# The experts' output layer with the activations as the stationary operand

**Profile.** One profiled execution on the slowest core, in us unless ns is written; L12 is line 12 of the kernel. 1 busy time (PEld: TensorE's weight loads), 2 busy tenths in 40 slices (PEclk: granted clock), 3 DMA queues, 4 the chain that ended last, 5 costly groups with the idle time before them and its releaser, 6 DMA issues. The chain is left out here.

```text
span 2351.1 us, 33300 instructions
## 1 busy us (share of the span) xinstructions
PE 1954.1 (83%) x10208; PEld 1201.7 (51%) x10208; DVE 1513.2 (64%) x2687; ACT 827.6 (35%) x1540; POOL 945.8 (40%) x1011
## 2 busy tenths in 40 slices
PE   8976898979899989998999974308988898889955
PEld 5753444435555455554555544306655565656634
DVE  3544565657787968788788886615666666566634
ACT  3431121112232222222222223206666666666620
POOL 6101000000333422434223447745667666676740
PEclk9987999989999999999999985559999999999976
DMA  9867777777777777777777833138888888888749
GB/s 287 191 132 195 189 184 183 193 181 198 201 211 195 210 200 203 198 200 195 197 205 204 216 90 102 46 112 239 242 241 252 245 246 243 246 251 252 223 137 363
DMA packets 286758, 475.91 MB, mean 202 GB/s; under 512 B 118192, under 2 KB 190435, under 8 KB 263613
## 3 DMA queue, kind: packets, MB, share of 16 engines
q1 hardware_dynamic: 250013, 425.05, 67.1%
q0 software_dynamic: 30528, 34.27, 5.3%
q10 hardware_dynamic: 6048, 14.57, 1.7%
HBM read 392.67 MB, written 83.77 MB: 203 GB/s over the span
## 5 line engine op out<-in xcount | busy, mean ns | idle before, releaser
L969 POOL DMA_INDIRECT token_rows<-gate_rows,gate_index x392 | 414.2, 1057 | 964.4 <-DVE gate_index L1293 850.8
L1171 DVE TENSOR_TENSOR prod<-z_ps,r_all 119x896 f32<-119x896 f32 x512 | 544.5, 1084 | 173.5 <-PE z_ps L1084 151.1
L1503 POOL DMA_INDIRECT mixed<-exp_mix,exp_xt x474 | 469.5, 991 | 237.8 <-issue 128.4
L1088 PE MATMUL z_ps<-xq,band 112*119 112x448 f32 x1024 | 439.7, 566 | 39.1 <-DVE prod L1171 39.0
L1526 ACT ACTIVATE exp_hid<-exp_h_ps,exp_pack 128x384 f32<-128x384 f32 x632 | 345.6, 574 | 169.5 <-PE exp_h_ps L1569 166.9
L1088 PEld LDWEIGHTS z_ps<-xq,band 112*119 112x119 f32 x1024 | 185.4, 190 | 246.4 <-issue 180.3
L1569 PE MATMUL exp_h_ps<-exp_tok,exp_pack 128*128 128x384 f32 x1264 | 270.4, 357 | 15.8 <-issue 15.3
L1001 ACT ACTIVATE ob<-o_ps 128x448 f32<-128x448 f32 x64 | 34.9, 545 | 619.2 <-PE o_ps L1101 619.2
L1578 PE MATMUL exp_y_ps<-exp_hid,exp_pack 128*64 128x384 f32 x1264 | 245.0, 510 | 0.0
L1101 PE MATMUL o_ps<-prod,pick 119*32 119x448 f32 x2048 | 239.2, 560 | 0.9 <-DVE prod L1171 0.3
L1569 PEld LDWEIGHTS exp_h_ps<-exp_tok,exp_pack 128*128 128x128 f32 x1264 | 221.9, 195 | 24.1 <-issue 23.1
(11 more groups left out here) (205 smaller groups left out, 2132.0 us busy)
## 6 DMA issues: line engine op xcount, KB each, us to landing
xq<-xs SPq DMA_DIRECT2D x192, 896.0 KB
exp_pack<-packs SPq DMA_DIRECT2D x316, 321.5 KB
exp_xt<-token_rows SPq DMA_DIRECT2D x158, 120.0 KB
xs<-xpad SPq DMA_DIRECT2D x32, 448.0 KB, 5.7
co<-ob SPq DMA_DIRECT2D x64, 224.0 KB, 16.2
xin<-in_x_dram SPq DMA_DIRECT2D x8, 1568.0 KB, 11.4
merge_yt<-mixed ACTq DMA_DIRECT2D x28, 448.0 KB, 5.9
mixed<-exp_mix,exp_xt POOLq DMA_INDIRECT x474
```

The source lines that it names most:

```text
L969: pool.indirect_dma_start(out=token_rows[:, :], out_offset=bass.IndirectOffsetOnAxis(ap=index[b % RR][:, j:j + 1], axis=0), in_=rows[b % R ...
L1088: mm = nc.tensor.matmul(zt, band[t % BR][rows_in, at:at + MF], maps, start=True, stop=True)
L1171: nc.vector.tensor_tensor(prod[(NU * t + u) % PR][:, :, :].rearrange("p m (d x) -> p m d x", d=D), z_ps[(NU * t + u) % 3][0:MF, :, 0:CN].r ...
L1503: pool.indirect_dma_start(out=mixed[:, :], out_offset=bass.IndirectOffsetOnAxis(ap=xt[t % XT][:, j, ROW_ID:ROW_ID + 1].bitcast(U32), axis= ...
```

**Timings so far.**

- time before, median of three: 2348.11 us
- the profiled execution: 2352.93 us, its span 2351.1 us
- TensorE busy: 1954.1 us (83%)
- VectorE busy: 1513.2 us (64%)
- ScalarE busy: 827.6 us (35%)
- GpSimd busy: 945.8 us (40%)
- moved by DMA: 475.91 MB, mean 202 GB/s
- output products (L1578): 1264, 245.0 us busy
- turns back (L1589): 474, 87.4 us busy
- scatters (L1503): 474, 469.5 us busy

**Task.**

```python
def _L0_ffn_ref(x, Wg, bg, W1, b1, W2, b2):
    # D, H, E = 64, 256, 8
    xf = x.reshape(-1, D)
    gate_logits = xf @ Wg + bg
    top_w, top_i = jax.lax.top_k(gate_logits, 2)
    top_w = jax.nn.softmax(top_w, axis=-1)
    w_dense = jnp.sum(jax.nn.one_hot(top_i, E, dtype=xf.dtype) * top_w[..., None], axis=1)
    out = jnp.zeros_like(xf)
    for e in range(E):
        h = jax.nn.gelu(xf @ W1[e] + b1[e], approximate=False)
        out = out + w_dense[:, e:e + 1] * (h @ W2[e] + b2[e])
    return out.reshape(B, L, D)
```

**Change tried.** The output product now holds the gelu's output still (128 channels of the hidden layer by 128 tokens) and moves the 64 columns of the second layer's weights, so a token's row comes out on its own lane. There are 12 products of 64 columns for a tile where there were 8 of 384. The bias copies of ScalarE and VectorE, the turn back and their semaphores are gone; VectorE adds the bias to the whole tile in one sum, for which each expert's bias now lies in the pack as 64 columns repeated on all 128 lanes (706 columns a pack instead of 643). The output has three PSUM buffers instead of two and one for the turn back, and the weighing comes one turn of VectorE's loop earlier.

```diff
-PACK = 643
+PACK = 642 + C
...
-            for half in range(2):
-                pool.dma_start(b2_s[C * half:C * (half + 1), :], b2.rearrange("e d -> d e"),
-                               allow_slow_non_contiguous=True).then_inc(experts_in, 16)
+            pool.dma_start(b2_s[:, :, :], b2.partition_broadcast(P)).then_inc(experts_in, 16)
...
                 if t >= WT:
-                    sp.wait_ge(first_out, t - WT + 1)
-                    sp.wait_ge(second_out, t - WT + 1)
+                    sp.wait_ge(biased, t - WT + 1)
...
-            def first(t):
-                act.wait_ge(y_done, t + 1)
-                if t >= 2:
-                    act.wait_ge(back, t - 1)
-                nc.scalar.activation(ysb[t % 2][0:C, :], y_ps[t % 2][0:C, 0:N], ACT.Identity,
-                                     bias=pack[t % WT][0:C, 0, PACK_B2:PACK_B2 + 1]).then_inc(first_out, 1)
...
             def outputs(t):
                 pe.wait_ge(gelu_done, t * 4 + 4)
-                for blk in range(BLK):
+                if t >= YT:
+                    pe.wait_ge(biased, t - YT + 1)
+                for j in range(TILE_BLOCKS):
                     for e in range(2):
-                        at = PACK_W2 + C * blk
-                        mm = nc.tensor.matmul(y_ps[t % 2][C * e:C * (e + 1), 0:N], pack[t % WT][:, e, at:at + C],
-                                              hid[(t * 4 + BLK * e + blk) % 8][:, :],
-                                              start=blk == 0, stop=blk == BLK - 1)
+                        for blk in range(BLK):
+                            at = PACK_W2 + C * blk
+                            mm = nc.tensor.matmul(y_ps[t % YT][:, P * j + C * e:P * j + C * (e + 1)],
+                                                  hid[(t * 4 + BLK * e + blk) % 8][:, P * j:P * (j + 1)],
+                                                  pack[t % WT][:, e, at:at + C],
+                                                  start=blk == 0, stop=blk == BLK - 1)
                 mm.then_inc(y_done, 1)
-
-            def turn_back(t):
-                pe.wait_ge(first_out, t + 1)
-                pe.wait_ge(second_out, t + 1)
-                if t >= 1:
-                    pe.wait_ge(scaled, t)
-                for j in range(TILE_BLOCKS):
-                    mm = nc.tensor.transpose(t_ps[:, P * j:P * (j + 1)], ysb[t % 2][:, P * j:P * (j + 1)],
-                                             ident[:, :])
-                mm.then_inc(back, 1)
...
-            def second(t):
+            def weigh(t):
                 dve.wait_ge(y_done, t + 1)
-                nc.vector.tensor_scalar(ysb[t % 2][C:P, :], y_ps[t % 2][C:P, 0:N],
-                                        pack[t % WT][C:P, 1, PACK_B2:PACK_B2 + 1], None,
-                                        ALU.add).then_inc(second_out, 1)
-
-            def weigh(t):
-                dve.wait_ge(back, t + 1)
+                if t >= 1:
+                    dve.wait_ge(scaled, t)
+                shift = pack[t % WT][:, :, PACK_B2:PACK_B2 + C].unsqueeze(1).broadcast_to([P, TILE_BLOCKS, 2, C])
+                nc.vector.tensor_tensor(full[:, :, :, :],
+                                        y_ps[t % YT][:, 0:N].rearrange("p (j e c) -> p j e c", e=2, c=C),
+                                        shift, ALU.add).then_inc(biased, 1)
+                dve.wait_ge(biased, t + 1)
...
-                nc.vector.tensor_tensor(wy[:, :, :, :],
-                                        t_ps[:, 0:N].rearrange("p (j e c) -> p j e c", e=2, c=C),
-                                        by, ALU.mult).then_inc(scaled, 1)
+                nc.vector.tensor_tensor(wy[:, :, :, :], full[:, :, :, :], by, ALU.mult).then_inc(scaled, 1)
```

More of the change, by code:

```diff
@@ L213, in norm_stage @@
         b1_s = sb("b1_s", [P, HB])
-        b2_s = sb("b2_s", [P, E])
+        b2_s = sb("b2_s", [P, E, C])
         whole = sb("whole", [P, DUOS], I32)
@@ L274, in norm_stage @@
         CLEARED = 14
-        EXPERTS = 7 * 16
+        EXPERTS = 6 * 16
         tab = tables
@@ L462, in _ @@
                              (PACK_B1, b1_s[:, :].rearrange("p (e b) -> p e b", e=E)),
-                             (PACK_B2, b2_s[:, :].unsqueeze(2))):
+                             (PACK_B2, b2_s[:, :, :])):
                 pool.dma_start(parts[:, :, at:at + part.shape[2]], part,
@@ L1396, in expert_stage @@
 def expert_stage(nc, x, co, packs, token_rows, tile_table, mixed, ident, base):
-    XT, WT, HT, PT = 9, 6, 4, 4
+    XT, WT, HT, PT, YT = 9, 6, 4, 4, 3
     N = TILE
@@ L1421, in expert_stage @@
         hid = [sb(f"hid{i}", [P, N]) for i in range(8)]
-        ysb = [sb(f"ysb{i}", [P, N]) for i in range(2)]
+        full = sb("full", [P, TILE_BLOCKS, 2, C])
         wy = sb("wy", [P, TILE_BLOCKS, 2, C])
@@ L1427, in expert_stage @@
         x_ps = ps("x_ps", [P, 512])
-        y_ps = [ps(f"y_ps{i}", [P, 512]) for i in range(2)]
-        t_ps = ps("t_ps", [P, 512])
+        y_ps = [ps(f"y_ps{i}", [P, 512]) for i in range(YT)]
         spec_in = sem("spec_in")
@@ L1443, in expert_stage @@
         y_done = sem("y_done")
-        first_out = sem("first_out")
-        second_out = sem("second_out")
-        back = sem("back")
+        biased = sem("biased")
         scaled = sem("scaled")
@@ L1527, in gelu @@
                                      bias=pack[t % WT][:, e, PACK_B1 + blk:PACK_B1 + blk + 1]).then_inc(gelu_done, 1)
-            def first(t):
-                act.wait_ge(y_done, t + 1)
-                if t >= 2:
-                    act.wait_ge(back, t - 1)
-                nc.scalar.activation(ysb[t % 2][0:C, :], y_ps[t % 2][0:C, 0:N], ACT.Identity,
-                                     bias=pack[t % WT][0:C, 0, PACK_B2:PACK_B2 + 1]).then_inc(first_out, 1)
             for t in range(3):
                 take_high(t)
-            for t in range(TILES + 2):
+            for t in range(TILES):
                 for hb in range(4):
-                    if t < TILES:
-                        gelu(t, hb)
+                    gelu(t, hb)
                     if hb == 0 and t + 3 < TILES:
                         take_high(t + 3)
-                    if hb == 1 and t >= 2:
-                        first(t - 2)
         @block.tensor
@@ L1574, in outputs @@
                 pe.wait_ge(gelu_done, t * 4 + 4)
-                for blk in range(BLK):
+                if t >= YT:
+                    pe.wait_ge(biased, t - YT + 1)
+                for j in range(TILE_BLOCKS):
                     for e in range(2):
-                        at = PACK_W2 + C * blk
-                        mm = nc.tensor.matmul(y_ps[t % 2][C * e:C * (e + 1), 0:N], pack[t % WT][:, e, at:at + C],
-                                              hid[(t * 4 + BLK * e + blk) % 8][:, :],
-                                              start=blk == 0, stop=blk == BLK - 1)
-                mm.then_inc(y_done, 1)
-            def turn_back(t):
-                pe.wait_ge(first_out, t + 1)
-                pe.wait_ge(second_out, t + 1)
-                if t >= 1:
-                    pe.wait_ge(scaled, t)
-                for j in range(TILE_BLOCKS):
-                    mm = nc.tensor.transpose(t_ps[:, P * j:P * (j + 1)], ysb[t % 2][:, P * j:P * (j + 1)],
-                                             ident[:, :])
-                mm.then_inc(back, 1)
+                        for blk in range(BLK):
[4 more added lines that the diff above has]
+                                                  start=blk == 0, stop=blk == BLK - 1)
+                mm.then_inc(y_done, 1)
             turn(0)
             turn(1)
-            for t in range(TILES + 2):
+            for t in range(TILES + 1):
                 if t < TILES:
@@ L1602, in _ @@
                     outputs(t - 1)
-                if 0 <= t - 2 < TILES:
-                    turn_back(t - 2)
         @block.vector
@@ L1649, in _ @@
             take_turned(1)
-            for t in range(TILES + 3):
+            for t in range(TILES + 2):
                 if 0 <= t - 2 < TILES:
-                    second(t - 2)
-                if 0 <= t - 3 < TILES:
-                    weigh(t - 3)
+                    weigh(t - 2)
                 if t + 3 < TILES:
```

**Effect.** The edit cost 0.76% of the run time.

The kernel after took 2367.76 us (median of ten runs, 2360.24 to 2382.58) against 2351.95 us before (ten runs, 2339.83 to 2356.67): a ratio of 1.0076, with a 95% interval of 1.0053 to 1.0099. It is slower by about 16 us. The profiled execution of it has a span of 2366.1 us, 15.0 us longer than that of before (2351.1 us).

A forecast was written before the change was run, and what follows sets the result against it. It took SyncE's load queue, then GpSimd's scatters, to pace the experts' stage; perhaps 10 us from freed rows and 2 to 3 us from the last tile against some 15 us of bytes made about plus 2 us: 2350 us, range 2325 to 2388.

The forecast's parts named there:

- the main step: Experts' stage, TensorE: twelve output products of about 0.1 us each lower its tile from 3.65 to about 3.15 us.
- The 2.97 us read for 14 of them: Forecast's price source: 14 products of the new shape took 2.97 us at half clock, so about 0.1 us each at full.
- the added bytes: Experts' stage, pack loads: 64.5 KB more per tile, 6%, hold the queue 0.1 us longer per tile, some 15 us.
- The pace of the kernel before: Experts' stage: SyncE's queue paces tiles at 4.2 us with base loads, GpSimd at 3.83 afterwards, both above TensorE's 3.65.
- one wait fewer on the queue: Experts' stage: a small gain from the faster products, listed without its own size.
- a shorter last tile: End of the experts' stage: the faster products shorten the last tile, a gain of 2 to 3 us.
- almost nothing: Experts' stage: the claimed gain from faster TensorE products, since the queue's and GpSimd's paces stand above TensorE's 3.65 us.
- the buffers' term: Experts' stage: rows are freed one turn sooner, a gain of perhaps 10 us.
- The strongest way to slower: DMA engines have no room left: 10.2 MB more at 250 GB/s costs 41 us, giving 2389 us; slower overall had 0.30.

**Why the range held the time though the main step failed.**

Measured was 2367.76 us, a ratio of 1.0076; forecast was 2350 us, most likely no change (0.48), slower by over 0.5% with 0.30, range 2325 to 2388.

The main cause of the slowdown is TensorE: a tile's output products are 24 instructions of 0.108 us each, 2.60 us where the old products and the turns back took 1.75, and this lifts TensorE's tile from 3.65 to 4.41 us, above the 4.23 us at which the stage ran before.

**The step that failed: a tile's output products on TensorE.** The forecast was that TensorE's tile would fall from 3.65 to about 3.15 us, because it counted twelve products of 0.1 us. The 0.1 us was right (0.108 measured) and the count was wrong: each product with both operands in full 32-bit numbers is two instructions, so a tile has 24, and TensorE's tile rose instead of falling. The trace before had the evidence in its counts: the old products stood there 1264 times for 158 tiles, 8 a tile, where the code makes 4; so "12 products where there were 8", as the change was described, set products of the code against instructions of the trace. The gate's products, whose row gave the 0.1 us, stood 784 times where the code makes 392. The 2.97 us read for 14 of them was 7 products, not 14.

**What sets the measured time.** TensorE did not limit this stage before (3.65 us a tile against 4.23 us at which the rows were taken), and its new 4.41 us stand above everything else: between 1640 and 2240 us it is busy all the time, and from the first row to the last product the stage takes 29.1 us longer. With the output products halved, and nothing else changed, the kernel took 2335.21 us, 0.9937 of the time before. With the pack loads cut back to their old width it stayed at 2368.41 us, so the added bytes are not the cause. Against the 29.1 us stand two gains in this pair of traces, 7.5 us of an earlier start of the stage and 6.6 us at its end, which leave the 15.0 us.

**Why an instruction of 64 columns costs 0.108 us.** It is not the moving columns: with 128 of them in place of 64 the 24 instructions took the same 2.60 us and the kernel 2366.23 us. The load of the stationary operand is the reading that fits: the loads fill 59.5 of 60 us, and in the kernel before four loads of 64 columns, in turn to the two halves of the array, were done in 0.20 us, which speaks against a fixed cost of 0.108 us a load. A run with a narrower load alone was not made. The old form loaded 64 columns of weights and moved 384 tokens through them; the new form loads 128 by 128 hidden values for 64 columns of weights. The Trainium skill says in "TensorE: Matmul & The Clock Gate", section "LDWEIGHTS (loading the stationary operand)", that a load takes its columns divided by 1.2 in ns; for 128 columns this makes an estimate of 107 ns. The 108 ns from one instruction to the next in this trace agree; the record of a single load is 192 ns long, as the records overlap. The Trainium skill's page "Perfetto Trace Analysis", section "Identifying the Most-Contended Engine", asks to judge how close TensorE is to its limit by the busy share of its weight loads, beside its share of the peak arithmetic, and not by the busy share of its products. The case agrees: the loads went from 35.5 to 59.5 of 60 us between 1820 and 1880 us, while the products went only from 53.1 to 60.0.

**The pace of the kernel before.** That the loads, at 4.2 us a tile, and not TensorE set it fits the runs: with TensorE relieved to 3.08 us a tile, rows were still taken only every 4.14 us, and ScalarE still waited 67.4 us for them. Whether the queue's issuing or the DMA engines hold the rows back was argued in the forecast and is not shown.

**The gains that were forecast.** For a TensorE of 3.15 us a tile, one wait fewer on the queue, row buffers freed one turn sooner and a shorter last tile were to give some 12 us, and the added bytes to take 15. The kernel with half of the output products has such a TensorE (3.08 us) and the same packs, and took not 2 us more than the kernel before but 0.6% less, some 15 us. Against the kernel before with the wide packs (1.0037) it is about 24 us less. So a faster TensorE together with the rest of the change gains more than "almost nothing" where the loads pace. How much of it is TensorE's, how much the row buffers' and how much an earlier start of the stage (1566.9 against 1578.5 us in the traces) no run separates. In the kernel after the buffers' term had nothing to gain: ScalarE waited for rows 24 times, 63.9 us, between 1640 and 2180 us before, and not once after.

**The added bytes.** Forecast was 0.1 us a tile, some 15 us. The kernel before with 706 columns a pack took 9 us more (4 to 13 by the interval), and 0.11 us a tile more (4.34 against 4.23) in the trace of its slowest execution. The mechanism holds where the loads pace, at somewhat less than its size; the term did not apply to the kernel after. (The 1040 KB a tile of the forecast are 1058 by its own factors, 252 GB/s times 4.2 us; the 6% stand.) The strongest way to slower that was named, DMA engines without room at 2389 us, did not come about: they moved 262 GB/s in the kernel after and 268 with half of the products. The way to slower that came, TensorE above the loads, was not named.

**The end.** A gain of 2 to 3 us was forecast from the shorter last tile. From the last product to the end the trace shows 6.6 us less, and GpSimd's scatters no longer lag: its last one was issued 14.1 us after the last output instruction before and 6.4 us after. TensorE at 4.41 us a tile leaves time for three scatters of 1.28 us each.

That the range held the measured time was luck and not its terms: the slack of 0.6 us a tile between TensorE and the loads took up most of the 0.76 us that a tile's work on TensorE grew by.

**What to carry to other kernels.**

Before an operation is costed from a row, divide its count by the count in the code: a product with both operands in full 32-bit numbers was two instructions with two loads here. When the operands of a product are swapped, count the stationary loads first; with 64 columns behind each load of 128 the price did not depend on the columns, and 64 more came free. Whether the engine that gets dearer has slack is found in the pace of the stage: here it had 0.6 us a tile, and the change spent 0.76.

**What the runs showed of the hardware that was not expected.**

- The instructions of 64 and of 128 moving columns behind a 128 by 128 load take the same 0.108 us each, so the new form could have moved twice the columns at no cost. More than that would hardly come free: from the old products (1.44 us from the first of 8 to the turn back, in four pairs side by side with 384 columns each) an estimate for 128 columns is 0.12 us.
- A product whose two operands are both f32 stood in the trace as two instructions (3792 for 158 tiles of 12, 1264 for 158 of 4, 784 for 392), one of type fp32r as one (1264 for 158 tiles of 8), and so did the turns, which are f32 (474 for 158 tiles of 3).
- With half of the output products the granted clock was 0.89 between 1820 and 1880 us, with TensorE busy for 52.28 of 60 us, where it was 1.00 with TensorE busy throughout and 0.97 in the kernel before (53.11 us). After TensorE had sat idle for 1.84 us the granted clock was 0.56, close to the lower of the two levels (1.2 GHz of 2.4), and the eight hidden products took 2.6 instead of 1.65 us, as in this timeline of the kernel with half of the products:

```profile
1882.17 2.63 PE L1553 MATMUL exp_h_ps<-exp_tok,exp_pack 128*128 128x384 f32 x8 [1.84 <-DVE exp_tok L1593]
...
1886.81 1.66 PE L1553 MATMUL exp_h_ps<-exp_tok,exp_pack 128*128 128x384 f32 x8
```

What the lower clock cost this kernel, if anything, no run shows; it was faster than the kernel before all the same.
